# Two mixture-of-experts layers on one core: the input turning of a block runs four blocks in advance instead of three

### What is the reference?

```
x = x + attn_a(layernorm(x))      # linear attention, 16 heads
x = x + ffn(layernorm(x))         # first expert layer
x = x + attn_b(layernorm(x))      # fast-weight memory
x = x + ffn(layernorm(x))         # second expert layer

def ffn(h):                       # H = 128, E = 8 experts, F = 512
    g = softmax(h @ Wr)
    top2_w, top2_idx = top_k(g, 2); top2_w = top2_w / sum(top2_w)
    hid = relu(einsum('bsh,ehf->bsef', h, W1))
    expert_out = einsum('bsef,efh->bseh', hid, W2)
    return sum(take(expert_out, top2_idx) * top2_w)
```

### Which lines change?

In both layers TensorE's `turn` and ScalarE's `turned` of a block come one round earlier: block 3 before the loop, and block j+4 in round j. The buffers are the same as before (two banks for the turned rows, four slots for their copies), and so are the fetches and all other orders.

```diff
-SLOTS, HID_SLOTS, W1_SLOTS, W1_AHEAD = 20, 4, 6, 5
+SLOTS, HID_SLOTS, W1_SLOTS, W1_AHEAD, TURNED_AHEAD = 20, 4, 6, 5, 4
...
             ffn.turn(pe, 2)
             ffn.hidden(pe, 1)
+            ffn.turn(pe, 3)
             for j in range(BLOCKS):
-                if j + 3 < BLOCKS:
-                    ffn.turn(pe, j + 3)
+                if j + TURNED_AHEAD < BLOCKS:
+                    ffn.turn(pe, j + TURNED_AHEAD)
                 if j + 2 < BLOCKS:
                     ffn.hidden(pe, j + 2)
                 ffn.output(pe, j)
...
             ffn.turned(act, 2)
             ffn.relu(act, 1)
+            ffn.turned(act, 3)
             for j in range(BLOCKS):
-                if j + 3 < BLOCKS:
-                    ffn.turned(act, j + 3)
+                if j + TURNED_AHEAD < BLOCKS:
+                    ffn.turned(act, j + TURNED_AHEAD)
                 if j + 2 < BLOCKS:
                     ffn.relu(act, j + 2)
                 ffn.weigh(act, j)
```

### What does the profiler show before the change?

The page is one execution under the profiler, slowest core; times in us unless marked ns, Lnnn a source line. Parts: engine busy times, 40 slices in busy tenths (PEclk is TensorE's granted clock), DMA queues, the critical chain, the costliest instruction groups (busy, mean ns, idle before and its releaser), DMA issues.

```text
span 970.0 us, 31662 instructions
## 1 busy us (share of the span) xinstructions
PE 925.8 (95%) x11919; PEld 688.7 (71%) x11919; DVE 558.7 (58%) x1992; ACT 542.2 (56%) x1082; POOL 370.3 (38%) x386
## 2 busy tenths in 40 slices
PE   7999999999999999996999989999999999999995
PEld 6446656665679999994554566569457779989994
DVE  5235554454377562214769748786876887786114
ACT  2543243333313566553776675776678585757773
POOL 2300322412323676654132012021432264877773
PEclk9999999999999999997999999999999999999998
DMA  8844224314402332314011120102022722233446
GB/s 225 231 89 89 50 67 106 81 39 102 111 17 66 84 98 81 87 37 156 22 46 46 47 89 1 47 25 77 21 64 76 222 55 70 66 81 90 108 125 218
DMA packets 80308, 82.77 MB, mean 85 GB/s; under 512 B 12207, under 2 KB 63236, under 8 KB 79648
## 3 DMA queue, kind: packets, MB, share of 16 engines
q1 hardware_dynamic: 67056, 60.39, 23.7%
q0 software_dynamic: 10176, 19.04, 6.4%
q10 hardware_dynamic: 2928, 1.31, 0.6%
HBM read 53.96 MB, written 27.64 MB: 84 GB/s over the span
## 4 chain that ended last, share of the span: by engine, by line
PE 28%; DVE 11%; ACT 4%; issue 4%; DMA 3%; SPq 2%; POOL 1%; DVEq 0%; POOLq 0%
PE b_ring L1995 9%; PE b_g L2017 4%; PE b_ring L1467 4%; PE b_ring L1937 3%; PE b_ring L1478 3%; PE b_g L2048 3%; ACT early L2176 2%; DVE b_kq L2418 2%; PE b_ring L2065 1%; ACT b_outT L2188 1%; DVE b_coef L2329 1%; DVE b_prod L2326 1%; POOL expert_parts L1440 1%; DMA expert_parts<-b_v,late 1%; PE b_s L2004 1%
## 5 line engine op out<-in xcount | busy, mean ns | idle before, releaser
L1995 PE MATMUL b_ring<-late,b_qkT 128*128 128x512 f32 x256 | 121.8, 613 | 5.6 <-DVE b_kq L2418 4.3
L2418 DVE SCALAR_TENSOR_TENSOR b_kq<-b_exp,b_ring 128x512 f32<-128x512 f32 x128 | 83.1, 683 | 35.7 <-ACT b_exp L2154 33.9
L279 POOL DMA_INDIRECT expert_rows<-f_route_sent,f_route_place_id x64 | 62.7, 980 | 97.7 <-DVE f_route_place_id L235 50.9
L2154 ACT ACTIVATE b_exp<-b_ring 128x512 f32<-128x512 f32 x128 | 73.6, 604 | 31.7 <-PE b_ring L1995 19.7
L1995 PEld LDWEIGHTS b_ring<-late,b_qkT 128*128 128x128 f32 x256 | 45.6, 191 | 62.9 <-issue 41.0
L1126 ACT ACTIVATE phik<-a_ring 128x512 f32<-128x512 f32 x64 | 38.2, 597 | 81.4 <-PE a_ring L960 81.4
L279 POOL DMA_INDIRECT expert_rows<-g_route_sent,g_route_place_id x48 | 52.9, 1101 | 75.2 <-PE b_ring L2065 29.2
L1478 PE MATMUL b_ring<-wide,b_v 128*128 x568 | 76.3, 278 | 0.8 <-ACT b_v L1508 0.5
L1467 PE MATMUL b_ring<-b_v,b_kq 128*128 128x128 f32 x568 | 75.9, 277 | 0.6 <-issue 0.4
L1440 POOL DMA_INDIRECT expert_parts<-phiqT,a_rn_wide x59 | 60.2, 1021 | 40.9 <-PE a_ring L1467 15.0
L1467 PE MATMUL a_ring<-phik 128*128 128x128 f32 x568 | 75.1, 275 | 0.4 <-ACT phik L1488 0.4
(11 more groups left out here) (365 smaller groups left out, 1830.7 us busy)
## 6 DMA issues: line engine op xcount, KB each, us to landing
a_rn_wide<-norm_compact SPq DMA_DIRECT2D x28, 512.0 KB, 8.4
wide<-in_L_ffn_W SPq DMA_DIRECT2D x32, 256.0 KB, 5.7
a_rn_wide<-expert_rows SPq DMA_DIRECT2D x71, 65.0 KB
b_coef<-gram_compact SPq DMA_DIRECT2D x4, 1024.0 KB, 4.9
late<-expert_rows SPq DMA_DIRECT2D x56, 65.0 KB
x<-in_L_attn_a_x SPq DMA_DIRECT2D x8, 256.0 KB, 4.1
early<-expert_parts SPq DMA_DIRECT2D x4, 512.0 KB, 8.4
gram_compact<-wide SPq DMA_DIRECT2D x32, 64.0 KB
```

The costliest lines, as they stand in the source:

```text
L279: pool.indirect_dma_start(self.rows, bass.IndirectOffsetOnAxis(self.place_id[:, k, n:n + 1], 0), self.sent[:, n, k, :], None).then_inc(sel ...
L1995: pe.matmul(ring[n % 4][:, :], w, hT[:, g % 2, half * 512:half * 512 + 512], start=True, stop=True)\
L2154: act.activation(exps[:, n % EXPS, :], ring[n % 4][:, :], ACT.Exp, bias=-1.0).then_inc(S["exp_ready"], 1)
L2418: dve.scalar_tensor_tensor(out=kq[:, p % 2, half:half + FOURS // 2, slot:slot + T * FOUR], in0=exps[:, n % EXPS, :].rearrange("p (a n) -> ...
```

### How long did it take before?

| what | value |
|---|---|
| median of three runs | 971.11 us (969.62 to 972.24) |
| the profiled execution | 971.99 us, its span 970.0 us |
| TensorE matmul busy | 925.8 us (95%) |
| VectorE busy | 558.7 us (58%) |
| ScalarE busy | 542.2 us (56%) |
| GpSimd busy | 370.3 us (38%) |
| first expert layer, TensorE's blocks | from 298 us on, first to last turning 298.6 to 434.5 us |
| second expert layer, TensorE's blocks | from 811 us on, first to last turning 811.1 to 951.7 us |

### Did it help?

About level: a run takes 0.31% more time than it did.

With the turning four blocks ahead the kernel took 973.65 us (median of 27 runs), the kernel before in the same sessions 970.96 us (27 runs). The ratio is 1.0031, with a 95% interval of 1.0017 to 1.0046: slower, by about 3 us. The profiled execution of the changed kernel took 975.14 us, its span 973.1 us; those of before are 971.99 and 970.0 us. Busy times barely moved (TensorE 924.1 us against 925.8). What moved is where TensorE waits.

The account below looks back on a forecast made before the run. The prediction took TensorE to bound both expert layers and added fetch waits of 1.9 us (second layer) and 1.2 us (first): 971.1 + 1.9 + 1.2 = 974.2 us, range 971.8 to 976.8 us.

Parts of the forecast that it names:

- Turning earlier takes no wait away, and the work is the same: Both expert layers: turned rows and copies are never awaited mid-layer; the number of matmuls and copies stays the same.
- First layer: block 4 waits about 1.2 us for block 5: First layer's start: block 5 lands at about 302.8 us, block 4's turning wanted at 301.6 us; about 1.2 us lost.
- Second layer: 1.9 us over blocks 40, 42 and 44: Second layer: block 44's turning stays at 902 us, awaiting block 45's fetch; 1.9 us lost over these three turnings.
- All other fetches have more than a block of slack: Both layers: all other fetches looked at have over a block of slack, the first layer's second table included; no loss added.
- 2.6 us: Slack claimed for the fetch at the first layer's second table, about 2.6 us.
- a lower clock behind a wait: A clock dip after a wait, or a later fetch of block 49, could add 1 to 2 us.
- the new order costs a little in every round: First layer alone: half of the measured 2.7 us over 71 rounds, through ScalarE's copies ahead of the relu; no chance given.
- the loss lies between the layers: Memory layer between the expert layers: the loss lies there, 3.1 us longer in the profiled pair; no chance given.

### Why was the prediction right?

The kernel became slower by 0.31% (1.0017 to 1.0046), 973.65 us against 970.96 us. The main cause is that TensorE, which sets the pace of both expert layers, asks for each block's rows one round (1.9 us) earlier while the fetches come no sooner, and so stands still where a fetch was only just in time: its waits for fetched rows grew from 0.3 to 4.0 us in the profiled executions, of which 1.3 us is paid for by a wait for the routing that falls away. Removed by going back to three blocks ahead in just the tight rounds, with the new order left in 102 of 142 rounds, the loss was gone (ratio 1.0005, 0.9986 to 1.0024); put into the other 40 rounds alone, the new order gave 1.0025 (0.9997 to 1.0052), and the same waits for fetched rows were back in the profile, 0.8 and 2.4 us. With five blocks ahead the loss grew to 14.3 us.

Point by point, as the prediction put it:

- *Turning earlier takes no wait away, and the work is the same.* Right. Between two turnings in the second layer, away from the tight places, lay 1.89 us with three ahead (907.83 to 909.72 us) and 1.90 us with four (908.18 to 910.08 us).
- *First layer: block 4 waits about 1.2 us for block 5.* Right: the wait was 1.16 us on the weight load (0.9 us on the matmul), and the layer went from 141.3 to 142.3 us. The sum was made of three rows: where the turning now stands in the order, the pace of the fetches (1.1 us each), and the landing time of one of them.
- *Second layer: 1.9 us over blocks 40, 42 and 44.* Right in place, a little too large; the mis-sized term is this one: these three waited 0.97 + 0.21 + 0.40 = 1.6 us where before there were 0.3 us, so 1.3 us more. The calculation took SyncE's row of fetches as fixed from the layer's start. Counted from the first turning, the fetch of block 45 went out after 87.8 us (902.20 less 814.4) against 88.8 us before. That isn't an effect of the change: in two kernels with three ahead in these rounds it went out after 86.4 and 87.9 us. The profile from which the prediction was made was the late one. Already its fetch of block 36 went out after 67.8 us, against 66.0 to 66.4 us in the five other kernels with three or four ahead; just before that fetch, TensorE had run at the lower clock (granted clock 0.76 between 863 and 870 us), GpSimd had waited 2.34 us for TensorE, and SyncE's longest wait for a result to be stored was 7.8 us, against 6.3 us after. The rows suggest that one led to the other; no run shows it.
- *All other fetches have more than a block of slack.* Wrong, and the largest single wait was missed by it. Block 24 of the second layer is the first of a new part of the block table, which VectorE writes in parts and from which SyncE reads where a block's rows lie. Before, the fetch of block 25 was issued at 857.70 us, its rows landed at 859.67 us, and block 24 was turned at 859.75 us: a slack of about nothing. After, TensorE waited 1.56 us there. The trace of before had this in its rows; the prediction weighed only the boundary at block 40 of the first layer. Blocks 38, 48 and 50 of the second layer also had less than a round there, 1.5, 1.2 and 1.4 us from landing to turning; with four ahead in both layers none of them made TensorE wait, with five blocks 38 and 48 did. And one trace doesn't fix a slack: at block 40 of the first layer the rows landed 3.3 us before the turning in the profile of before, but 1.6 and 1.4 us before it in two other kernels with three ahead there. The "2.6 us" of the prediction wasn't a safe margin.
- *Not seen: a wait that falls away.* Shortly behind block 24, TensorE of the kernel before waited 1.34 us for VectorE to mark the routed experts. While TensorE now stands still at block 24, VectorE gets on with that, and this wait was gone in all four kernels that turn block 24 four or five ahead, and it was there (1.2 to 1.5 us) in all three that turn it three ahead. The two misses nearly cancel: +1.56 and -1.34 us.

So the second layer's share is 1.3 + 1.56 - 1.34 = 1.5 us by waits, and with the first layer's 1.0 us this gives 2.5 us of the 2.7 to 3.0 us measured. The mechanism was the predicted one, but that the predicted sum, 1.9 + 1.2 = 3.1 us, came out so close is in part luck: the two terms it had missed nearly cancel. The possible extra that the prediction named, a lower clock behind a wait, didn't come with four ahead: no stretch of lower clock lies in either expert layer of that profile.

What isn't shown: the split between the layers by time. Four ahead in the first layer alone measured 1.0030 (1.0011 to 1.0050), in the second alone 1.0014 (0.9994 to 1.0034). By waits the shares are 1.0 us (1.0010) and 1.5 us (1.0015): the second lies in its interval, the first just below its own. So the first layer alone may cost more than its one wait, by something these runs don't show; and the case for the tight rounds as the cause rests on the waits in the profiles together with the times, since the time with the new order in these rounds alone isn't clear of no change by itself. The lengths of the second layer in single executions don't settle it either: 147.3 us before, 146.8 us after, 146.5 and 144.8 us in two other kernels with three ahead in the tight rounds (the first of these two with a chance wait of 1.4 us for a fetch in it). Before's 147.3 us include about 1.6 us at a lower clock behind the routing wait, which the other two kernels with the same wait don't have.

A rival cause was that the new order costs a little in every round. It is refuted by the round of 1.9 us in both kernels, by the first layer of 141.1 us with four ahead in 65 of 71 rounds, and by the growth with the distance. Another was that the loss lies between the layers, where the profiled execution after was 3.1 us longer. But a kernel whose code is that of before up to the second layer had 378.6 us there against 371.2 us, so that part spreads by itself; the profile of before has the shortest of all seven.

### What carries over to other kernels?

Running a consumer further ahead of its own pipeline helps only if something in between was late; if the stage in front of it is a fetch, it also takes one round from the slack of every fetch. Before changing such a distance, list every place where the fetches start anew (the start of the layer, each part of a table, slots that come free late, extra stores in the same queue) and compare landing and use at each: a slack below one round turns into a wait on the engine that sets the pace. Where the gain is wanted elsewhere, keep the short distance at those places; a list of turnings for each round, shared by both engines, did that here at no cost that the times show (ratio 1.0005, 0.9986 to 1.0024). One trace gives a slack only roughly: the same landing came 2 us nearer to its use in another execution.

### What did the runs show of the hardware?

A wait on TensorE can cost more than itself, through the clock. With blocks turned five ahead, after gaps of 1.84, 3.50 and 2.02 us behind a fetch, the matmuls that followed ran for a while at the lower of the two levels (1.2 instead of 2.4 GHz): eight records covering 1.92 to 1.95 us instead of 1.06 us. Around the first of these gaps the granted clock by stretch is (columns: stretch, its length, busy time and instructions of each engine, granted clock, DMA share, GB/s):

```profile
370.00:378.00 8.00, 6.16 (x53) 5.94 (x52) 1.53 (x4) 3.71 (x10) 4.04 (x4) 0.97 0.28 76
378.00:386.00 8.00, 8.00 (x61) 8.00 (x60) 1.42 (x4) 3.64 (x11) 4.01 (x4) 0.81 0.34 81
```

TensorE was busy without a gap in the second stretch, and the clock was only 0.81 of full. The Trainium skill says in "TensorE: Matmul & The Clock Gate", section "HAM oscillation — how this bites in real kernels", that waits for a DMA can throttle TensorE so that the work behind them starts cold; these rows agree, and two of the three waits were shorter than the 3 to 5 us of that section's example. The length of the gap alone didn't decide it: a gap of 1.34 us before the change was followed by a granted clock of 0.76 between 863 and 870 us, while gaps of 1.56 us (after the change), 1.65 us (four ahead in the second layer alone) and 1.46 us (four ahead in all but the tight rounds) left it at 1.00 in the rows around them. So in these profiles one wait of this size cost either itself or about 1.6 us more. With one profiled execution of each kernel, they don't show whether the kernel or the execution decides which.
